# Three operand turns of a language model tower moved from TensorE to crossbar transfers

### What is the reference?

```python
h = _L0_tok_ref(x, ...)                  # two post-norm layers, D = 256, 64 sequences of 128 tokens
h = h + _L0_attn_ref(_layernorm(h), ...) # gated slot attention
h = h + _L0_ffn_ref(_layernorm(h), ...)  # 8 experts, top 2, and a shared one
...
def _L0_attn_ref(hidden_states, norm_weight, w_q, w_k, w_v, w_f, gnorm_weight, w_o):
    h = _rmsnorm(hidden_states, norm_weight)
    q = _swish(h @ w_q.T).reshape(B, T, H, DK)
    k = _swish(h @ w_k.T).reshape(B, T, H, DK)
    v = _swish(h @ w_v.T).reshape(B, T, H, DV)
    f = jax.nn.log_sigmoid(h @ w_f.T).reshape(B, T, H, M) / GATE_NORM
    s = 1.0 - jnp.exp(f)
    o = _gsa_scan(tm(q), tm(k), tm(v), tm(s), tm(f))
    ...
    o = _rmsnorm(_swish(o), gnorm_weight)
    return o @ w_o.T
...
def _L0_ffn_ref(x, router_w, gate_w, up_w, down_w, shared_gate_w, shared_up_w, shared_down_w):
    scores = jax.nn.softmax(xf @ router_w, axis=-1)
    topk_scores, topk_idx = jax.lax.top_k(scores, TOP_K)
    ...
```

### What does the change do?

The normed input of the slot attention, its output and the normed input of the experts are halved token by token, the high half by ScalarE and the low one by VectorE, into fp16 tiles. Two crossbar transfers for each pair and operand, issued by the sync queue, then turn both halves into the tile that the products read. The scheduler gets rows of 3.0 us for them. The router multiplies fp16 halves in three passes in place of fp32. The addition under each inverse root moves from VectorE to GpSimd. Three PSUM banks are no longer taken by these turns, and the scheduler lays out all operations anew.

```diff
-    row("nstat/D", 1.5, ["o3.1/G"], ["norm/D"])
-    row("nroot/G", .85, ["nstat/D"], ["norm/D"])
-    row("norm/D", .85, ["nroot/G"], ["gx/P"])
-    row("gx/P", .45, ["norm/D"])
-    row("gx/A", .62, ["gx/P"], ["q/P", "k/P", "fv0/P", "fv1/P"])
+    row("nstat/D", 1.2, ["o3.1/G"], ["norm/D"])
+    row("nroot/G", 1.25, ["nstat/D"], ["norm/D"])
+    row("norm/D", .85, ["nroot/G"], ["gx/D"])
+    row("gx/A", .62, ["norm/D"], ["gx/S"])
     row("gx/D", .74, ["gx/A"])
+    row("gx/S", 3.0, ["gx/D"], ["q/P", "k/P", "fv0/P", "fv1/P"])
     for n in "qk":
-        row(n + "/P", 1.35, ["gx/D"])
+        row(n + "/P", 1.35, ["gx/S"])
...
-    row("o/D", .72, ["o/P", "zsum/D"], ["ot/P", "ssq/A"])
+    row("o/D", .72, ["o/P", "zsum/D"], ["ot/D", "ssq/A"])
     row("otanh/A", .66, ["o/D"], ["osw/D"])
     row("osw/D", .72, ["otanh/A"])
-    row("ssq/A", 1.3, ["osw/D"], ["root/D"])
-    row("ot/P", .45, ["osw/D"])
-    row("ot/A", .62, ["ot/P"], ["w/P"])
+    row("ssq/A", 1.3, ["osw/D"], ["root/G"])
+    row("ot/A", .62, ["osw/D"], ["ot/S"])
     row("ot/D", .74, ["ot/A"])
-    row("root/D", .2, ["ssq/A"], ["root/G"])
-    row("root/G", .85, ["root/D"], ["res./D"])
-    row("w/P", 1.35, ["ot/D"])
+    row("ot/S", 3.0, ["ot/D"], ["w/P"])
+    row("root/G", 1.25, ["ssq/A"], ["res./D"])
+    row("w/P", 1.35, ["ot/S"])
     row("res./D", 1.0, ["w/P", "root/G"], ["fnorm/D", "keep_h/S"])
     row("keep_h/S", 2.5, ["res./D"])
-    row("fstat/D", 1.5, ["res./D"], ["fnorm/D"])
-    row("froot/G", .85, ["fstat/D"], ["fnorm/D"])
-    row("fnorm/D", .85, ["froot/G"], ["mx/P", "scat/G"])
-    row("mx/P", .45, ["fnorm/D"])
-    row("mx/A", 1.25, ["mx/P"], ["router/P", "keep_x/S"])
-    row("mx/D", .74, ["mx/A"])
-    row("keep_x/S", 2.5, ["mx/D"])
-    row("router/P", .95, ["mx/A"])
+    row("fstat/D", 1.2, ["res./D"], ["fnorm/D"])
+    row("froot/G", 1.25, ["fstat/D"], ["fnorm/D"])
+    row("fnorm/D", .85, ["froot/G"], ["ml/D", "scat/G"])
+    row("mh/A", .62, ["fnorm/D"], ["mt/S"])
+    row("ml/D", 1.1, ["mh/A"])
+    row("mt/S", 3.0, ["ml/D"], ["router/P", "keep_x/S"])
+    row("keep_x/S", 2.5, ["mt/S"])
+    row("router/P", .7, ["mt/S"])
...
+                def turn_x(g):
+                    if g:
+                        sp.wait_ge(*filled(g - 1, "rl"))
+                        sp.wait_ge(xp_stored, 16 * g)
+                    sp.wait_ge(xn_ready, 2 * g + 2)
+                    for j in range(G):
+                        sp.dma_start(XP[:, :, :, j * P:(j + 1) * P].rearrange("p a k t -> p (a k) t"),
+                                     XNP[:, j].rearrange("p a d -> p (a d)"), transpose=True).then_inc(xm_ready, 16)
+
+                def turn_slot(g):
+                    if g:
+                        for name in ("q", "k", "fv0", "fv1"):
+                            sp.wait_ge(*filled(g - 1, name))
+                    sp.wait_ge(zl_ready, g + 1)
+                    for j in range(G):
+                        sp.dma_start(ZG[:, :, :, j * P:(j + 1) * P].rearrange("p a k t -> p (a k) t"),
+                                     XSP[:, j].rearrange("p a d -> p (a d)"), transpose=True).then_inc(zt_ready, 16)
+
+                def turn_o(g):
+                    if g:
+                        sp.wait_ge(*filled(g - 1, "w"))
+                    sp.wait_ge(ol_ready, g + 1)
+                    for j in range(G):
+                        sp.dma_start(ZO[:, :, :, j * P:(j + 1) * P].rearrange("p a k t -> p (a k) t"),
+                                     OP[:, j].rearrange("p a d -> p (a d)"), transpose=True).then_inc(ot_ready, 16)
+
                 def keep_x(g):
-                    sp.wait_ge(xm_ready, g + 1)
+                    sp.wait_ge(xm_ready, 16 * G * (g + 1))
...
                 def slot(g, n, stem, q):
-                    if stem == "gx":
-                        pe.wait_ge(xs_ready, g + 1)
-                        turn(g, XS, n)
-                    elif stem in ("q", "k"):
-                        pe.wait_ge(*taken(g, "gx"))
+                    if stem in ("q", "k"):
+                        pe.wait_ge(zt_ready, 16 * G * (g + 1))
                         vacant(g, n)
...
-                    elif stem == "ot":
-                        pe.wait_ge(os_ready, g + 1)
-                        turn(g, O, n)
                     elif stem == "w":
-                        pe.wait_ge(*taken(g, "ot"))
+                        pe.wait_ge(ot_ready, 16 * G * (g + 1))
                         vacant(g, n)
                         for j in range(G):
                             i = by_token(ps(g, n)[:, j * D:(j + 1) * D], both(Wao), ZO2, j)
                         done(g, n, i)
 
                 def moe(g, n, stem):
-                    if stem == "mx":
-                        pe.wait_ge(xn_ready, g + 1)
-                        turn(g, XN, n)
-                    elif stem == "router":
-                        pe.wait_ge(*taken(g, "mx"))
+                    if stem == "router":
+                        pe.wait_ge(xm_ready, 16 * G * (g + 1))
                         vacant(g, "rl")
                         for j in range(G):
-                            i = products(ps(g, "rl")[:, j * NE:(j + 1) * NE],
-                                         [(XF[:, k, j * P:(j + 1) * P], rw[:, k]) for k in range(KB)])
+                            i = by_token(ps(g, "rl")[:, j * NE:(j + 1) * NE], both(rwp), both(XP), j)
                         done(g, "rl", i)
...
                     if stem == "gx":
-                        past(g - 1, "q", "k", "fv0", "fv1")
-                        high(g, n, ZG[:, 0], zh_ready)
+                        after(zt_ready, 16 * G * g)
+                        act.wait_ge(xs_ready, g + 1)
+                        act.activation(XSP[:, :, 0], XS, ACT.Copy).then_inc(zh_ready, 1)
                     elif stem == "ot":
-                        past(g - 1, "w")
-                        high(g, n, ZO[:, 0], oh_ready)
+                        after(ot_ready, 16 * G * g)
+                        act.wait_ge(os_ready, g + 1)
+                        act.activation(OP[:, :, 0], O, ACT.Copy).then_inc(oh_ready, 1)
...
-                    if stem == "mx":
-                        after(xp_stored, 16 * g)
-                        past(g - 1, "rl")
-                        act.wait_ge(*filled(g, n))
-                        act.activation(flat(XF), ps(g, n)[:], ACT.Copy)
-                        take(g, n, flat(XP[:, 0]))
+                    if stem == "mh":
+                        after(xm_ready, 16 * G * g)
+                        act.wait_ge(xn_ready, 2 * g + 1)
+                        act.activation(XNP[:, :, 0], XN, ACT.Copy).then_inc(mh_made, 1)
...
                 def inverse_root(g, at):
-                    pool.wait_ge(var_ready[at], g + 1)
+                    c = (3 if at[0] in "mo" else 2) * g
+                    var = ssq[:] if at == "r" else NORM[at][1][:, :, 1]
+                    if at == "r":
+                        pool.wait_ge(sq_ready, g + 1)
+                    else:
+                        pool.wait_ge(var_ready[at], g + 1)
+                    pool.tensor_tensor(NORM[at][2][:], var, floor_of["o" if at == "f" else at[0]][:], ALU.add).then_inc(rstd_ready[at], 1)
+                    pool.wait_ge(rstd_ready[at], c + 1)
                     pool.tensor_tensor(NORM[at][3][:], NORM[at][2][:], minus_half[:], ALU.pow).then_inc(rstd_ready[at], 1)
...
-                def stats(at, src, eps=EPS):
-
-                    stat, mv, vare = NORM[at][:3]
+                def stats(at, src):
+
+                    stat, mv = NORM[at][:2]
                     for j in range(G):
                         i = dve.bn_stats(stat[:, j], src[:, j])
                     link(i)
                     for j in range(G):
                         i = dve.bn_aggr(mv[:, j], stat[:, j])
-                    link(i)
-                    dve.tensor_scalar(vare[:], mv[:, :, 1], eps, None, ALU.add).then_inc(var_ready[at], 1)
+                    i.then_inc(var_ready[at], 1)
...
                     elif stem == "gx":
                         dve.wait_ge(zh_ready, g + 1)
-                        low(g, n, ZG)
+                        dve.tensor_tensor(XSP[:, :, 1], XS, XSP[:, :, 0], ALU.subtract).then_inc(zl_ready, 1)
                     elif stem == "ot":
                         dve.wait_ge(oh_ready, g + 1)
-                        low(g, n, ZO)
+                        dve.tensor_tensor(OP[:, :, 1], O, OP[:, :, 0], ALU.subtract).then_inc(ol_ready, 1)
                     elif stem in ("q", "k"):
...
-                    if stem == "mx":
-                        dve.wait_ge(*taken(g, n))
-                        dve.tensor_tensor(flat(XP[:, 1]), flat(XF), flat(XP[:, 0]), ALU.subtract).then_inc(xm_ready, 1)
+                    if stem == "ml":
+                        dve.wait_ge(mh_made, g + 1)
+                        dve.tensor_tensor(XNP[:, :, 1], XN, XNP[:, :, 0], ALU.subtract).then_inc(xn_ready, 1)
```

(103 more changed lines are left out.)

48 lines of the change are left out of this document (21 added, 27 removed).

### What did one profiled run look like?

The page is one execution under the profiler, slowest core; times in us unless marked ns, Lnnn a source line. Parts: engine busy times, 40 slices in busy tenths (PEclk is TensorE's granted clock), DMA queues, the critical chain, the costliest instruction groups (busy, mean ns, idle before and its releaser), DMA issues.

```text
span 2275.4 us, 52285 instructions
## 1 busy us (share of the span) xinstructions
PE 2154.2 (95%) x18981; PEld 1897.5 (83%) x18981; DVE 1737.2 (76%) x4217; ACT 1487.4 (65%) x3347; POOL 1239.1 (54%) x1349
## 2 busy tenths in 40 slices
PE   3399999999999999999999999999897999999998
PEld 2289888888888888888888888888776888898887
DVE  3466788888888888888888888878887665665777
ACT  3467777777777777777677777676642455554555
POOL 0166555655555655555655555545322666664776
PEclk7599999999999999999999999999999999999999
DMA  5900011222111222111221111223343665744676
GB/s 181 306 15 11 6 53 62 71 73 97 61 66 61 75 84 80 66 62 65 72 103 61 66 62 69 75 86 124 110 158 135 204 182 165 252 126 117 209 223 189
DMA packets 135869, 243.73 MB, mean 107 GB/s; under 512 B 22848, under 2 KB 63744, under 8 KB 135616
## 3 DMA queue, kind: packets, MB, share of 16 engines
q1 hardware_dynamic: 98736, 157.87, 19.8%
q0 software_dynamic: 32400, 81.06, 12.1%
q10 hardware_dynamic: 4480, 1.46, 0.3%
HBM read 137.55 MB, written 138.15 MB: 121 GB/s over the span
## 4 chain that ended last, share of the span: by engine, by line
PE 81%; DVE 7%; DMA 4%; ACT 2%; issue 2%; POOL 1%; SPq 0%; DVEq 0%; ACTq 0%; POOLq 0%
PE bank L1184 36%; PE bank L1274 14%; PE bank L891 7%; PE bank L1212 5%; PE bank L1343 5%; PE bank L941 4%; PE bank L1320 3%; PE bank L1253 2%; DMA arena<-xs_by_expert,ridx 2%; PE bank L1300 1%; PE bank L900 1%; PE bank L1395 1%; ACT arena L975 1%; DVE arena L1023 1%; PE bank L1246 1%
## 5 line engine op out<-in xcount | busy, mean ns | idle before, releaser
L1492 ACT ACTIVATE arena<-bank,bupc 128x256 f32<-128x256 f32 (+1 forms) x1024 | 394.3, 503 | 129.4 <-PE bank L1184 127.7
L1274 PE MATMUL bank<-Wdn,arena 128*128 128x256 f16 x3072 | 372.4, 273 | 0.3 <-DVE arena L1750 0.3
L1184 PE MATMUL bank<-arena,Wup 128*128 128x256 f16 x3072 | 362.2, 273 | 2.0 <-DVE arena L1712 1.5
L1274 PEld LDWEIGHTS bank<-Wdn,arena 128*128 128x128 f16 x3072 | 296.4, 98 | 42.2 <-DVE arena L1750 0.5
L1184 PEld LDWEIGHTS bank<-arena,Wup 128*128 128x128 f16 x3072 | 300.5, 98 | 36.9 <-DVE arena L1712 1.7
L891 PE MATMUL bank<-arena 128*128 128x256 f16 x2760 | 321.6, 273 | 5.1 <-DMA arena<-x_pairs 4.1
L891 PEld LDWEIGHTS bank<-arena 128*128 128x128 f16 x2760 | 270.2, 98 | 38.2 <-DMA arena<-x_pairs 5.8
L1428 ACT ACTIVATE arena<-bank 128x512 f32<-128x512 f32 (+2 forms) x352 | 191.3, 563 | 146.7 <-PE bank L1184 136.3
L1750 DVE TENSOR_TENSOR arena<-arena 128x512 f16<-128x512 f32 x256 | 198.4, 787 | 71.3 <-ACT arena L1492 70.3
L1612 POOL TENSOR_TENSOR arena<-arena,gb 128x512 f32<-128x512 f32 x128 | 163.8, 1279 | 127.5 <-ACT arena L1435 124.8
L1606 POOL TENSOR_TENSOR rstd_m<-vare_m,minus_half 128x2 f32<-128x2 f32 x64 | 66.0, 1030 | 240.8 <-DVE vare_m L1700 240.3
(11 more groups left out here) (219 smaller groups left out, 4735.2 us busy)
## 6 DMA issues: line engine op xcount, KB each, us to landing
xs_by_expert<-zero SPq DMA_DIRECT2D x32, 2048.0 KB, 8.0
y_by_slot<-arena SPq DMA_DIRECT2D x71, 256.0 KB, 2.1
h_rows<-arena SPq DMA_DIRECT2D x32, 256.0 KB, 2.1
x_pairs<-arena SPq DMA_DIRECT2D x32, 256.0 KB, 2.0
arena<-x_pairs SPq DMA_DIRECT2D x32, 256.0 KB, 4.6
arena<-h_rows SPq DMA_DIRECT2D x32, 256.0 KB, 4.7
out<-arena SPq DMA_DIRECT2D x32, 256.0 KB, 2.8
expert_weights<-arena SPq DMA_DIRECT2D x10, 768.0 KB, 5.5
```

Of the source, the lines that this page charges most:

```text
L1184: i = pe.matmul(dst, lhs, rhs, start=(n == 0), stop=(n == len(pairs) - 1))
L1274: i = pe.matmul(ps(g, n)[:, j * D:(j + 1) * D], xa[:, k, j * P:(j + 1) * P], wa[:, k], start=q + j + k + p == 0, stop=q == 3 and j == G - ...
L1492: i = act.activation(dst[:, m], ps(g, n)[:, m * GT:(m + 1) * GT], ACT.Relu, scale=IWS, bias=bupc[:, l, 2 * q + m:2 * q + m + 1])
```

### How long did it take before?

| what | value |
|---|---|
| median of three runs | 2274.1 us (2268.11 to 2277.15) |
| the profiled execution's own time | 2277.13 us |
| its span | 2275.4 us |
| TensorE matmul busy | 2154.2 us (95%) |
| VectorE busy | 1737.2 us (76%) |
| ScalarE busy | 1487.4 us (65%) |
| GpSimd busy | 1239.1 us (54%) |
| share of TensorE in the chain that ended last | 81% |

### What was expected?

TensorE alone was taken to bound the kernel from 200 to 1400 us. Turns 52 us less, router 7 us more, so 45 us less; with 8 us allowed for late transfers, 37 us gain: 2237 us, range 2214 to 2295.

### Faster or slower?

New time over old: 0.9895, so faster.

The changed kernel takes 2251.36 us (median of four runs, 2246.55 to 2252.92) where the kernel before took 2275.62 us (four runs). The ratio is 0.9895, with a 95% interval from 0.9867 to 0.9924: faster by 24 us.

The account below looks back on a forecast made before the run.

Parts of the forecast that it names:

- TensorE bounds the first stage: Between 200 and 1400 us only TensorE binds; work taken off it shortens the span one for one while its queue stays full.
- Three turns off TensorE: Slot input, slot output and expert input: 12 fp32 matmuls per pair, 1.64 us, leave TensorE; 52 us over 32 pairs.
- the price of 0.136 us: Cost per fp32 turn matmul on TensorE, from 684 matmuls that kept it busy for 93.3 us.
- The router in fp16 passes: Router on TensorE: 0.96 us per pair in fp32 becomes 1.18 us in fp16, 7 us more over 32 pairs.
- the lighter or heavier load of the other engines: Halving ahead of the turns, and seven small additions per pair on GpSimd instead of VectorE, fit into free time.
- Late transfers: Turned operands on the sync queue, the expert input behind a 2048 KB clear: some end late, 8 us allowed in all.
- The strongest way to the other side: Crossbar transfers land several microseconds late; TensorE stands 1 us at three places per pair, 96 us in all, about 2325 us.

### Why the prediction came out inside its range, and what it had wrong

The main cause of the 24 us: TensorE was full from 200 to 1400 us, and the change took 1.91 us of its work off each pair of sequences; of that, 0.84 us per pair were lost again to a wait that had cost nothing before. A pair took 48.32 us before and 47.25 us after. The wait is VectorE's, at the norm that writes the expert input: it stood there for 3.6 us per pair, until GpSimd's scatter, the transfer that writes the previous pair's normed tokens to the rows of their experts, had read the same tile. In the new order that scatter runs beside the sync queue's 2 MB clear of those rows. With the clear moved away from the scatter a pair took 46.41 us and the kernel 2215.88 us; with the old clear and a second tile for the expert input a pair took 46.41 us as well, and the kernel 2222.26 us.

- That TensorE bounds the first stage, and that its work counts one for one there: right. With twelve transposes per pair put back into the kernel with the moved clear, it took 2256.32 us instead of 2215.88 us, with TensorE full in both.
- Three turns off TensorE, forecast at 52 us: too much. The twelve transposes cost 1.31 us per pair, 42 us over 32 pairs, where 1.64 us was forecast. The step that failed is the price of 0.136 us, the busy time of a group of instructions divided by their number. The matmuls of neighbouring groups overlap, and each group's busy time counts the overlap for itself: before the change, the groups of TensorE from 400 to 1300 us add up to 1011 us in a stretch of 900 us. From the start of four transposes to the start of the next product the same trace has 0.44 us, 0.11 us each, which is what they cost when put back. The Trainium skill says in "Perfetto Trace Analysis", section "Identifying the Most-Contended Engine", that the busy share of matmuls is not a good measure of how close a kernel is to roofline, because they are pipelined. Of the pipelining this trace shows the overlap, 1011 us in 900.
- The router in fp16 passes, forecast at 7 us more: wrong in sign. With the old fp32 products put back ahead of the new ones a pair took 0.81 us more. What is left for the fp16 passes is then 1.31 + 0.81 - 1.91 = 0.21 us per pair, if nothing else on TensorE changed its pace; in the trace the next product starts 0.31 us after the first of them, and where the other 0.1 us went no run shows. Forecast were 1.18 us. So the new form saves 0.5 to 0.6 us per pair, 16 to 19 us over 32 pairs. The forecast took the duration of one weight load, 98 ns, for the distance between two. The trace after has all twelve loads of a pair within 0.46 us. Together TensorE lost 1.91 x 32 = 61 us of work and not 45.
- That the lighter or heavier load of the other engines fits into their free time: right in the sum, wrong at one place. VectorE was busy for some 242 us of 300, and yet it stood for 3.6 us per pair at the norm of the expert input, with an operation behind it that TensorE needed.
- Late transfers, forecast at 8 us in all: the right kind of loss, mis-sized and at another place. The crossbar transfers land in 2.4 us, and TensorE's matmuls waited for them for 2.0 us in all. What came late was GpSimd's scatter. Beside the 2 MB clear it landed in 6.55 us in one pair, and in 5.95 to 8.10 us in the others that the trace's chain of waits shows, instead of 2.4, with the DMA engines at 0.84 of their time, and the norm had to wait until the tile had been read. Moving the clear alone took the kernel from 2251.36 to 2215.88 us, so this cost 35 us: 0.84 x 22 = 18 us in the evenly paced pairs, 14 us in the last ones, where the stretch from the product that ranks the 23rd pair's tokens to the first expert tile fell from 332.1 to 317.8 us, and the rest in the expert stage. The second tile, with the clear left in place, gave back 29 of the 35 us.
- The strongest way to the other side, TensorE standing for late crossbar transfers at three places in each pair: did not come about.

Two misses went against each other, so that it was in part luck that the time fell into the range. The gain on TensorE was 16 us larger than summed (61 to 45) and the loss 27 us larger than allowed (35 to 8). By these terms 26 us of gain were left, and 24 us were measured, where 37 us had been forecast. The kernel with the moved clear took 58 us less than the kernel before measured beside it (2273.44 us), close to the 61.

The Trainium skill says in "DMA: Bandwidth & Descriptors", section "Queues, rings and completion order", that each DMA engine takes turns between the queues that have work for it. The trace agrees in so far as a scatter from GpSimd's queue landed in 6.55 us instead of 2.4 beside a clear from the sync queue. How the engines shared their time no run shows.

### What carries over to other kernels?

A fixed order that is laid out anew moves every operation, and with them transfers that nobody touched: after such a change, look for large background transfers that now start beside a small one that somebody waits for, and issue them where the engines are idle. Price a removed matmul by the distance from the start of its group to the start of the next in a full stretch, or by putting the work back, and not by a group's busy time divided by its count. An engine with a fifth of its time free can still hold the bound one, if a wait in its list stands ahead of the operation that the bound one needs.

### What did the runs show of the hardware?

A crossbar transfer of 128 KB of fp16 within the on-chip memory landed in 2.4 us (median of 192), a plain store of twice the size before the change in 2.0 to 2.1 us, and TensorE's matmuls waited for all the crossbar transfers together for 2.0 us. The Trainium skill says in "Advanced Engine Details and Errata", section "X-Bar Transpose (TRN2)", that transposing transfers are as fast as regular ones. The landing times here do not bear that out at this size: half the bytes landed 0.3 to 0.4 us later, though the plain ones went to another memory, so that no run compares like with like.

Twelve products of a 128x128 fp16 tile with 8 columns held TensorE for 0.31 us from the start of the first to the start of the next product, the eight fp32 records of the same shape before for 0.81 us, so that three fp16 passes were cheaper than one product in fp32.

The norms of two 128x256 tiles that took 410 ns each in the kernel after took 830 ns each on average with the moved clear and with the second tile alike, where TensorE stayed full all the same. The average mixes two durations. With the moved clear, the first of a pair ran beside a product of GpSimd and the second did not:

```profile
1026.18 1.26 POOL L1653 TENSOR_TENSOR arena<-arena,gb 128x512 f32<-128x512 f32 x1
...
1026.33 1.26 DVE L1743 TENSOR_SCALAR arena<-arena,mv_f,rstd_f 128x256 f32<-128x256 f32 x1 [0.64 <-POOL rstd_f L1643]
...
1027.51 0.40 DVE L1743 TENSOR_SCALAR arena<-arena,mv_f,rstd_f 128x256 f32<-128x256 f32 x1
```

Of the 64 such norms of that execution, the 29 that ran beside this product took 0.49 to 1.36 us, and the other 35 took 0.40 to 0.42 us. That the two engines hinder each other there is what this points to; no run tests it.
